# Attention's first loads moved into the encoders' program, last stores awaited later, another order of turns and measured quarters

### Which function is being tuned?

```python
def enc(W1, b1, g, be, W2, b2):
    h = gelu(_ln(x @ W1.T + b1, g, be))
    return (h @ W2.T + b2).reshape(Bsz, N, D)
sr, si = enc(er_W1, ...), enc(ei_W1, ...)
qr, qi, kr, ki, vr, vi = heads(sr @ Wq_r.T + bq_r), ...
mag = sqrt(ar ** 2 + ai ** 2 + 1e-08) * HD ** (-0.5)
w = softmax(mag, axis=-1)
attn_r, attn_i = out_r @ Wo_r.T + bo_r, out_i @ Wo_i.T + bo_i
R, I = attn_r int_Wr - attn_i int_Wi, attn_r int_Wi + attn_i int_Wr
f = cos(phase) * strength[..., None]
sup_r = einsum('bijd,bjd->bd', f, R)
sup_i = einsum('bijd,bjd->bd', f, I)
sup_r, sup_i = sup_r / norm, sup_i / norm
mr = sup_r @ meas_Mr.T - sup_i @ meas_Mi.T
mi = sup_r @ meas_Mi.T + sup_i @ meas_Mr.T
amp = sqrt(mr ** 2 + mi ** 2)
z = gelu(_ln(amp @ post_W.T + post_b, post_g, post_be))
h = maximum(concatenate([z, r_x], axis=1) @ W_top1 + b_top1, 0.0)
h = maximum(h @ W_top2 + b_top2, 0.0)
y = h @ W_top3
```

### Which lines change?

Three things are changed. First, SyncE issues the first four weight pieces and the first two loads of states at the end of the encoders' program, into addresses that are free by then; the encoders' tiles are laid out in another order for that. Second, the stores of the last block are no longer awaited at the end of the encoders' program, but where attention first overwrites or reads what they concern. Third, in the measurement the turns are renumbered, TensorE measures three parts of quarter 0 ahead of `sup_turn(4)`, all of quarter 1 ahead of `sup_turn(5)` and three parts of quarter 2 ahead of `sup_turn(6)`, the negated weights come two pieces earlier, and VectorE adds the squares one piece after ScalarE's turn for them.

```diff
-        raw = sb("enc_raw", [P, RING, 2, KB, N512], F32)
-        w_high = sb("enc_w_high", [P, RING, KB, N512], F32R)
...
+        a_high = sb("enc_a_high", [P, ARING, KB, N512], F32R)
+        w_high = sb("enc_w_high", [P, RING, KB, N512], F32R)
+        blk_z = sb("enc_block_z", [P, 2 * BT, N512], F32)
...
+            sp.wait_ge(low_stored[0], 64 * ENC)
+            for i in range(4):
+                sp.dma_start(first_w[:, i], w_qkv[0, :, i // 4, i % 4]).then_inc(w_ld[i], 16)
+            sp.wait_ge(low_stored[2], 32 * ENC)
+            for n in range(2):
+                sp.wait_ge(high_stored[n], 16 * (4 * ENC - 2))
+                sp.dma_start(first_rows[n], s_scr[n, 0, :, :, :, :, 0:P].rearrange("p x e k b -> p (x e k) b")
+                             ).then_inc(s_ld[n], 16)
...
-            for n in range(2):
-                act.wait_ge(high_stored[n], 16 * 4 * ENC)
+            act.wait_ge(high_stored[0], 16 * 4 * ENC)
             act.wait_ge(low_stored[0], 64 * ENC)
-            act.wait_ge(low_stored[1], 32 * ENC)
             act.wait_ge(low_stored[2], 32 * ENC)
...
-    SPLIT_AT, NEGATE_AT = 33, 37
-    OUT_TURNS = [(0, 0, 40), (0, 1, 41), (0, 2, 43), (0, 3, 44), (1, 0, 46), (1, 1, 48), (1, 2, 49), (1, 3, 50),
-                 (2, 0, 54), (2, 1, 55), (2, 2, 57), (2, 3, 58)]
-    AMP_TURNS = [(0, 45), (1, 51), (2, 60)]
+    SPLIT_AT, NEGATE_AT = 33, 35
+    OUT_TURNS = [(0, 0, 39), (0, 1, 40), (0, 2, 41), (0, 3, 43), (1, 0, 45), (1, 1, 46), (1, 2, 47), (1, 3, 49),
+                 (2, 0, 54), (2, 1, 55), (2, 2, 57), (2, 3, 59)]
+    AMP_TURNS = [(0, 45), (1, 51), (2, 61)]
     LATE_SLOTS = 5
+    LAST_STORES = 16 * ENC * 4, 16 * ENC * 2
...
-            for i in range(RAW):
-                sp.dma_start(w_raw[:, i], w_qkv[0, :, i // KB, i % KB]).then_inc(w_ld[i], 16)
-            for i in range(STEPS):
+            for i in range(2, STEPS):
                 U, n = divmod(i, MODS)
                 T = U % TILES
-                if i >= 2:
-                    hold(projected, (i - 1) * PARTS)
+                hold(projected, (i - 1) * PARTS)
+                if U == BT and n == MODS - 1:
+
+                    for done, count in zip(last_stored, LAST_STORES):
+                        sp.wait_ge(done, count)
...
+                if n == 0 and U < 2:
+
+                    act.wait_ge(last_stored[U], LAST_STORES[U])
...
             def measured(i):
+                for q, at in AMP_TURNS:
+                    if at == i:
+                        amplitudes(q)
                 for q, m, at in OUT_TURNS:
                     if at == i:
                         out_squares(q, m)
-                for q, at in AMP_TURNS:
-                    if at == i:
-                        amplitudes(q)
...
                 for q, m, at in OUT_TURNS:
-                    if at == i:
+                    if at + 1 == i:
                         out_sums(q, m)
...
             sup_turn(3)
-            sup_turn(4)
             measure(0, 0)
             measure(0, 1)
             measure(0, 2)
+            sup_turn(4)
             measure(0, 3)
-            measure(1, 0)
+            for m in range(KB):
+                measure(1, m)
             sup_turn(5)
-            for m in range(1, KB):
-                measure(1, m)
             measure(2, 0)
             measure(2, 1)
+            measure(2, 2)
             sup_turn(6)
-            measure(2, 2)
             measure(2, 3)
             sup_turn(7)
```

More of the change, by code:

```diff
@@ L38, with encoders @@
 LEFT, TOPS, RIGHT = 0, 1, 2
-def encoders(nc, x_st, w_enc, w_top1x, b1, g1, be1, b2, bt1, identity, ids, tables, strength, s_scr, h1x_scr):
+def encoders(nc, x_st, w_enc, w_top1x, b1, g1, be1, b2, bt1, identity, ids, tables, strength, s_scr, h1x_scr, w_qkv, first_w,
+             first_rows, w_ld, s_ld, last_stored):
     HALVES, XC, _, KB, HB = x_st.shape
@@ L168, in sem @@
             return ctx.enter_context(nc.semaphore(name))
+        a_high = sb("enc_a_high", [P, ARING, KB, N512], F32R)
+        w_high = sb("enc_w_high", [P, RING, KB, N512], F32R)
+        blk_z = sb("enc_block_z", [P, 2 * BT, N512], F32)
+        w_low = sb("enc_w_low", [P, RING, KB, N512], F32R)
+        a_temp = sb("enc_a_temp", [P, KB, N512], F32)
+        blk_x = sb("enc_block_x", [P, 2 * BT, N512], F32)
         raw = sb("enc_raw", [P, RING, 2, KB, N512], F32)
-        w_high = sb("enc_w_high", [P, RING, KB, N512], F32R)
-        w_low = sb("enc_w_low", [P, RING, KB, N512], F32R)
-        a_high = sb("enc_a_high", [P, ARING, KB, N512], F32R)
+        blk_y = sb("enc_block_y", [P, 2 * BT, N512], F32)
         a_low = sb("enc_a_low", [P, ARING, KB, N512], F32R)
-        a_temp = sb("enc_a_temp", [P, KB, N512], F32)
         h_rows = sb("enc_h_rows", [P, HALVES * BT, D], F32)
-        blk_x = sb("enc_block_x", [P, 2 * BT, N512], F32)
-        blk_y = sb("enc_block_y", [P, 2 * BT, N512], F32)
-        blk_z = sb("enc_block_z", [P, 2 * BT, N512], F32)
         ident = sb("enc_ident", [P, P], F32)
@@ L240, in encoders @@
         split_low = sem("enc_split_low")
-        high_stored = [sem(f"enc_high_stored_{n}") for n in range(2)]
-        low_stored = {blk: sem(f"enc_low_stored_{name}") for blk, name in ((0, "x"), (1, "y"), (2, "z"))}
+        high_stored = [sem("enc_high_stored_0"), last_stored[0]]
+        low_stored = {0: sem("enc_low_stored_x"), 1: last_stored[1], 2: sem("enc_low_stored_z")}
         low_sem = {(0, 1): low_stored[0], (1, 0): low_stored[0], (1, 1): low_stored[1], (0, 0): low_stored[2]}
@@ L673, in attend_and_project @@
 def attend_and_project(nc, s_scr, w_qkv, b_qk, w_out, wo_high, wo_low, rows, spare, b_v, b_o, w_int, identity, o_scr, a_scr,
-                       ws_scr, z_scr, strength, len_sq, w_meas, wm_scr, sup_scr, top_weights, top_consts, b_post, h1x_scr):
+                       ws_scr, z_scr, strength, len_sq, w_meas, wm_scr, sup_scr, top_weights, top_consts, b_post, h1x_scr,
+                       w_raw, w_ld, s_ld, last_stored):
     MODS, HALVES = s_scr.shape[:2]
@@ L757, in attend_and_project @@
         wv_low = over(8, "att_wv_low", [P, ENC, KB, HD], F32R)
-        w_raw = over(16, "att_w_raw", [P, RAW, COLS], F32)
         bias = over(28, "att_bias", [P, QK], F32R)
@@ L871, in sup_banks @@
             return banks[:, 0:2] if t < 2 else banks[:, 6:8]
-        w_ld = [sem(f"att_w_loaded_{i}") for i in range(RAW)]
         consts_ld = sem("att_consts_loaded")
-        s_ld = [sem(f"att_s_loaded_{i}") for i in range(2)]
         w_high_done = sem("att_w_high_done")
@@ L2483, in dlrm_tower @@
             nc.semaphore("y_stored") as y_stored:
-        encoders(nc, x_st, w_enc, w_top1x, b1, g1, be1, b2, bt1, identity, ids, (tbl_0, tbl_1, tbl_2, tbl_3),
-                 strength, s_scr, h1x_scr)
         with ExitStack() as ctx:
@@ L2489, in dlrm_tower @@
                 pass
-            w_high = ctx.enter_context(nc.sbuf_tensor("w_high", [P, ENC, KB, N512], F32R))
-            w_low = ctx.enter_context(nc.sbuf_tensor("w_low", [P, ENC, KB, N512], F32R))
-            rows = ctx.enter_context(nc.sbuf_tensor("rows", [P, BT * ENC * N512], F32))
+            with nc.sbuf_tensor("w_high", [P, ENC, KB, N512], F32R) as w_high, \
+                    nc.sbuf_tensor("w_low", [P, ENC, KB, N512], F32R) as w_low, \
+                    nc.sbuf_tensor("rows", [P, BT * ENC * N512], F32) as rows, \
+                    nc.sbuf_tensor("att_below_w_raw", [P, 2 * ENC * KB * 256], F32), \
+                    nc.sbuf_tensor("att_w_raw", [P, 4, w_qkv.shape[4]], F32) as w_raw:
+                pass
+            w_ld = [ctx.enter_context(nc.semaphore(f"att_w_loaded_{i}")) for i in range(4)]
+            s_ld = [ctx.enter_context(nc.semaphore(f"att_s_loaded_{i}")) for i in range(2)]
+            last_stored = [ctx.enter_context(nc.semaphore(f"enc_last_{x}_stored")) for x in ("high", "low")]
+            first_rows = [rows[:].rearrange("p (s y b) -> p s y b", s=2, b=P)[:, n] for n in range(2)]
+            encoders(nc, x_st, w_enc, w_top1x, b1, g1, be1, b2, bt1, identity, ids, (tbl_0, tbl_1, tbl_2, tbl_3),
+                     strength, s_scr, h1x_scr, w_qkv, w_raw, first_rows, w_ld, s_ld, last_stored)
+            ctx.enter_context(nc.sbuf_tensor("att_base", [P, 3 * ENC * KB * N512], F32))
             top_parts = attend_and_project(nc, s_scr, w_qkv, b_qk, w_out, w_high, w_low, rows, spare, b_v, b_o, w_int, identity,
                                            o_scr, a_scr, ws_scr, z_scr, strength, len_sq, w_meas, wm_scr, sup_scr,
-                                           (w_post, w_top1z, w_top2), (g_post, be_post, b_top2, w_top3), b_post, h1x_scr)
+                                           (w_post, w_top1z, w_top2), (g_post, be_post, b_top2, w_top3), b_post, h1x_scr,
+                                           w_raw, w_ld, s_ld, last_stored)
             top(nc, *top_parts, spare[:, 2 * ENC * KB * N512:], len_sq, y, y_stored)
```

### What does the profiler show before the change?

The page is one execution under the profiler, slowest core; times in us unless marked ns, Lnnn a source line. Parts: engine busy times, 40 slices in busy tenths (PEclk is TensorE's granted clock), DMA queues, the critical chain, the costliest instruction groups (busy, mean ns, idle before and its releaser), DMA issues. The chain is left out here.

```text
span 2796.3 us, 31972 instructions
## 1 busy us (share of the span) xinstructions
PE 2560.7 (92%) x12456; PEld 2159.8 (77%) x12456; DVE 2154.0 (77%) x2114; ACT 1398.5 (50%) x2298; POOL 512.8 (18%) x260
## 2 busy tenths in 40 slices
PE   8999999999999999999599999998899788964568
PEld 6888888888888888888488878887688666854566
DVE  5786775778787774878268989999867799978855
ACT  3222446433322346333237777777854576546631
POOL 6000000000000000000117777777523000000000
PEclk9999999999999999999899999999899989986779
DMA  8676653466877643466545665555666456643100
GB/s 296 220 270 234 226 186 121 177 234 251 331 285 252 231 180 128 178 232 246 184 122 174 180 193 145 150 154 151 216 228 250 160 180 226 232 160 121 68 35 0
DMA packets 293833, 531.66 MB, mean 190 GB/s; under 512 B 15450, under 2 KB 191770, under 8 KB 284723
## 3 DMA queue, kind: packets, MB, share of 16 engines
q1 hardware_dynamic: 248754, 450.25, 46.9%
q10 hardware_dynamic: 43712, 79.18, 8.0%
q0 software_dynamic: 1216, 0.20, 0.1%
HBM read 431.00 MB, written 104.86 MB: 192 GB/s over the span
## 5 line engine op out<-in xcount | busy, mean ns | idle before, releaser
L323 ACT CAST enc_w_high<-enc_raw 128x1024 fp32r<-128x1024 f32 x238 | 249.9, 1050 | 742.4 <-PE enc_banks L24 706.7
L474 DVE TENSOR_TENSOR enc_w_low<-enc_raw,enc_w_high 128x1024 fp32r<-128x1024 f32 x238 | 290.9, 1222 | 280.4 <-ACT enc_w_high L323 279.9
L22 PE MATMUL enc_banks<-enc_a_high,enc_w_high 128*128 128x512 f32 x1008 | 393.1, 390 | 0.0
L24 PE MATMUL enc_banks<-enc_a_high,enc_w_low 128*128 128x512 f32 x1008 | 392.3, 389 | 0.0
L23 PE MATMUL enc_banks<-enc_a_low,enc_w_high 128*128 128x512 f32 x1008 | 392.1, 389 | 0.0
L22 PE MATMUL enc_banks<-enc_w_high,enc_a_high 128*128 128x512 f32 x896 | 351.0, 392 | 16.0 <-DVE enc_w_low L474 11.3
L23 PE MATMUL enc_banks<-enc_w_low,enc_a_high 128*128 128x512 f32 x896 | 350.3, 391 | 0.0
L24 PE MATMUL enc_banks<-enc_w_high,enc_a_low 128*128 128x512 f32 x896 | 350.0, 391 | 0.0
L1225 ACT ACTIVATE att_pv<-att_v,att_wts 128x128 f32<-128x128 f32 x976 | 292.8, 399 | 0.9 <-POOL att_wv_low L1603 0.9
L1603 POOL TENSOR_TENSOR att_wv_low<-att_w_raw,att_wv_high 128x256 fp32r<-128x256 f32 x16 | 18.2, 1152 | 1313.8 <-ACT att_wv_high L1174 1313.7
L1704 DVE TENSOR_TENSOR att_prod<-att_qk 128x3072 f32<-128x3072 f32 x64 | 235.8, 3684 | 2.9 <-POOL att_qk L1618 1.4
(11 more groups left out here) (276 smaller groups left out, 5599.3 us busy)
## 6 DMA issues: line engine op xcount, KB each, us to landing
enc_raw<-w_enc SPq DMA_DIRECT2D x384, 512.0 KB, 4.2
rows<-s_scratch SPq DMA_DIRECT2D x64, 1024.0 KB, 6.0
enc_block_z<-x_st SPq DMA_DIRECT2D x63, 512.0 KB, 5.7
enc_block_x<-x_st SPq DMA_DIRECT2D x33, 512.0 KB, 5.7
s_scratch<-enc_h_rows ACTq DMA_DIRECT2D x16, 1024.0 KB, 4.2
o_scratch<-att_pv ACTq DMA_DIRECT2D x64, 256.0 KB, 3.9
rows<-o_scratch SPq DMA_DIRECT2D x16, 1024.0 KB, 5.8
pos_z<-z_scratch SPq DMA_DIRECT2D x16, 1024.0 KB, 6.2
```

The lines of the kernel that those rows point to most:

```text
L22: pe.matmul(out, w_high, x_high, start=first, stop=False)
L24: return pe.matmul(out, w_low, x_high, start=False, stop=last)
L323: nc.scalar.copy(w_high[:, s % RING], raw[:, s % RING, 0]).then_inc(w_high_done, 1)
L474: nc.vector.tensor_tensor(w_low[:, s % RING], raw[:, s % RING, 0], w_high[:, s % RING].bitcast(F32), ALU.subtract).then_inc(w_low_done, 1)
```

### How fast was the old version?

| What | Value |
|---|---|
| median of 3 runs | 2796.88 us |
| lowest, highest | 2796.8, 2798.55 us |
| time of the profiled execution | 2798.06 us |
| its span | 2796.3 us |
| TensorE busy | 2560.7 us, 92% |
| TensorE weight loads busy | 2159.8 us, 77% |
| VectorE busy | 2154.0 us, 77% |
| ScalarE busy | 1398.5 us, 50% |
| GpSimd busy | 512.8 us, 18% |
| mean granted TensorE clock | 0.959 |

### Did it help?

Faster: a run takes 1.3% less time than it did.

| | before | after |
|---|---|---|
| median | 2797.72 us | 2762.34 us |
| lowest to highest | 2796.8 to 2799.43 us | 2761.81 to 2763.59 us |
| ratio, 95% interval | | 0.9872, 0.9857 to 0.9888 |
| span of the profiled execution | 2796.3 us | 2759.7 us |
| TensorE busy | 2560.7 us | 2558.1 us |

The change takes 35.4 us away (2797.72 - 2762.34), 1.3%. The engines do the same work; what went is idle time, in two places.

A forecast was written before the change was run, and what follows sets the result against it. Other engines than the busiest set the pace: the last weight piece's arrival at the border, VectorE waiting for squares in the measurement. 2796.9 - 10 (border) - 18 (measurement) = 2769 us, range 2759 to 2782.

The forecast's parts named there:

- The border, forecast at 10 us: Between the two programs: earlier barrier and earlier weight loads move attention forward by about 10 us (8 to 12).
- the barrier would come 4 us sooner: Border: VectorE waited 5.10 us for the barrier, mostly for stores now awaited later; the barrier comes an estimated 4 us sooner.
- the first thing in the way: Border, weights lying ready: the bias, done at 1361.63 before, would be done at about 1357.7 and hold up the rest.
- the chain of refills: Border: next weight piece asked for near 1358.5 instead of 1366.33; from there to the last cast 10 us instead of 11.7.
- the border's gain would count in full: Behind the border: attention, where TensorE is full, moves forward by about 10 us (8 to 12).
- The measurement, forecast at 18 us: Measurement, where VectorE is the pace: 18 of its 21.8 us of waits for squares come back; the rest stays with ScalarE.
- the 80.0 us: Measurement: TensorE, in order, stands 80.0 us at the superposition's turns while measurements needing nothing from them lie behind.
- The way to slower: Measurement: ScalarE stands for squares; TensorE 3 us late at twelve squares costs VectorE 36 us; 2803 us; chance of slower 0.03.

### Why was the prediction right or wrong?

**The outcome and its cause.** The kernel went from 2797.7 to 2762.3 us, 35.4 less, where 28 less had been forecast (2769, range 2759 to 2782). Two gains add up: one at the border between the programs `encoders` and `attend_and_project`, one in the measurement. With the border alone changed, the kernel took 2785.88 us, 10.7 less than the 2796.57 of the kernel before timed beside it; the step from there to 2762.34 us, 23.5, came with the measurement section. The larger part of that is TensorE's order. With its measurements moved ahead of the turns (the transposes of the finished superpositions) and nothing else changed, the kernel took 2780.09 us, 16.5 less, and VectorE's waits for squares (ScalarE's squares of what TensorE measured) fell from 21.8 to 2.8 us. That the measurement gains as much without the changed border was not run.

**The border, forecast at 10 us: right, by two errors that cancel.** The forecast said that the barrier would come 4 us sooner, that the projection's bias, which VectorE prepares from loaded constants, would then be the first thing in the way, and that the chain of refills (weight pieces 4 to 7, each loaded when an earlier one has been split) would then run faster. The barrier did come 4.1 us sooner (VectorE waited 1.01 us for it instead of 5.10) and the bias was in the way. But the bias needs constants, and these took longer: it was done 7.4 us after the barrier (1349.31 to 1356.72) and had taken 5.7 (1355.89 to 1361.63). With the last stores awaited early again, and the rest of the change kept, it took 5.5, so the constants' loads are slower while those stores are under way. Against that the chain from the first refill to the last weight cast took 7.5 us (1357.36 to 1364.82) where 10 had been estimated and 11.7 had been measured before. It took 7.5 to 7.8 us in the three kernels with early loads and 11.7 to 12.4 in the three without, and the weight loads that ScalarE issues there landed in 3.6 us (median) instead of 5.6. That this is because the two loads of states no longer run beside them fits, but no run tests it by itself. The sum from the encoders' last matmul to the last cast was 10.7 us less. With the stores still awaited early and the early loads kept it was 8.3 less, so awaiting the stores later is worth 2.4 of these and the early loads the rest. That the forecast's 10 came out is luck in part: the bias lost 1.7 us that it had not counted, and the chain of refills was 2.5 us shorter than it had estimated.

**Ready loads, later waits.** The trace shows the first loads at 1324 us, 33 us ahead of their first matmul, and the stores' completion no longer in front of the barrier. The Trainium skill, DMA: Bandwidth & Descriptors, section Rules for kernel authors, has this as a rule: "Issue the DMA early, do compute, wait on its semaphore late". This trace agrees, with a limit: the loads issued next ran beside the unfinished stores, and 1.7 us of the 4.1 were lost.

**The shift lasts.** That the border's gain would count in full rested on TensorE being full behind it (120.27 of 121 us busy before). The stretch of VectorE's last 32 pieces of superposition began 12.7 us sooner in the profile after (2506.70 to 2494.02), against 13.2 at the last weight, and with the border alone changed its 10.7 us came back in the time.

**The measurement, forecast at 18 us: the mechanism was right, the size was not.** The step that failed is the term of 18 us, which left 3.8 of VectorE's 21.8 us of waits with ScalarE and gave no row for it. Nothing stayed: in the kernel after no wait for squares shows in the last 32 pieces, and the stretch shrank by 23.6 us, from 181.10 to 157.49, 22.0 of it VectorE's idle time and 1.6 in the busy time of the same 176 instructions. ScalarE does still stand for TensorE, up to 5.16 us at a square, but VectorE asks a piece later and has work of its own in between. TensorE's order alone left 2.8 us of these waits; the rest of the section (later asking, renumbered turns, earlier negated weights) took them and more, another 4.4 us of the stretch (161.93 to 157.49).

**Why the order mattered.** TensorE waited 41.3, 16.8, 5.3 and 16.6 us at the last four turns of the superposition (80.0 in all), and behind the first three of them in its program stood measurements that did not need them. The Trainium skill, TensorE: Matmul & The Clock Gate, section Step-by-step: what each phase is for, says that TensorE pulls only weight loads ahead and that its matmuls stay in program order. The traces agree: with the measurements written ahead, the first three of these waits were gone (63.4 us) and the squares were there in time. But the forecast read the 80.0 us too widely. Behind the last turn stands only the quarter that needs it, and its wait stays (16.4 us); and of the 41.3 us at the first, 24.7 turned into a wait for the load of the columns that quarter 0 measures, so their data did not lie ready all that time. About 39 us of the 80.0 could be used (16.6, 16.8 and 5.3), still more than the 21.8 us that VectorE had lost.

**The way to slower did not come.** The forecast's strongest way to slower was that ScalarE, standing for squares ahead of the next unit's weights, would hold up VectorE by 3 us at each of twelve squares. TensorE did work at a low mean clock there (0.72 of full speed granted before, 0.74 after), but its first measurement now starts 33.3 us into the stretch instead of 51.5, and the only wait of VectorE on the superposition's weights is 2.2 us, as before (2.6).

**Scatter, no gain.** The encoders ended 2.5 us sooner in the profile after. The new layout of their tiles is not needed for that: the two kernels with the old layout that had only the measurement changed began the last matmul at 1341.03 and 1341.77 us, those with the new one at 1341.14, 1341.21 and 1342.34, and the profile before at 1343.64.

### What carries over to other kernels?

Where an engine that runs its program in order waits for long, look at what is written behind the wait: work whose data is already there belongs ahead of it. What it can gain is the idle time of the engine that consumes that work (here VectorE's 21.8 us of waits), not the wait that is filled (80.0 us). Letting the consumer ask one step later helps less by itself: here that alone gave 5.3 us, TensorE's order alone 16.5. When loads are moved ahead of a border, follow the chain to what is then in the way (here the bias and its constants) and price a chain of dependent refills without the transfers that used to run beside it.

### What did the runs show of the hardware that was not expected?

Small loads are slowed by a large store that runs beside them. SyncE's first two issues after the barrier took 1.45 us together while the last stores were under way, and 0.64 to 0.66 us when these had landed (the last store was issued at 1348.33 and took 4.8 us to land). The bias that needs the constants was done 7.4 us after the barrier, and 5.5 to 5.7 us when the stores had landed. Most of the difference is in the issuing: SyncE was done with issuing the load that the bias waits for, `att_small<-b_o`, 3.66 us behind the barrier instead of 2.09. The first two issues in either case:

```profile
1349.23 1.45 SPq L974 DMA_DIRECT2D att_prod<-b_qk  x2
```
```profile
1354.49 0.66 SPq L976 DMA_DIRECT2D att_prod<-b_qk  x2
```

The first line is from the timeline of the kernel after, the second from that of the same kernel with the last stores awaited early again.
